# Transposed scan: the matmul pieces that fill a step's banks moved by half a step, two of them side by side

## The diff under test

`turn` is split into `turn_dtx` and `turn_bc`. In slot T, TensorE now makes one running sum and then at most one other piece, eight times: the third decay piece of step T+1 comes after the third sum, `turn_dtx` and the blocks' pieces after the fourth, `turn_bc` after the sixth, and the first two decay pieces, now of step T+2, side by side after the seventh. The numbers of the fills and what waits for them follow. The preparation of a block starts one slot earlier on ScalarE, GpSimd and TensorE, and on VectorE it stands in other places of the slot. ScalarE's own order within a step stays.

```diff
--- before.py
+++ after.py
@@ -278,12 +278,15 @@
     offset = lambda q: CH * (steps[q][1] - blocks[steps[q][3]][1])
 
 
-    done, n = {}, 0
+    fill_of, n = {}, 0
     for T in slots:
-        if valid(T + 1):
-            n += TILES
-            done[T + 1] = n
-        n += 2 * (T + 6 in first_of) + (T + 7 in first_of)
+        order = [(T + 1, 2)] if valid(T + 1) else []
+        order += [("dt", T + 7, 0), ("dt", T + 7, 1)] * (T + 7 in first_of) + [("rows", T + 8)] * (T + 8 in first_of)
+        order += [(T + 2, 0), (T + 2, 1)] if valid(T + 2) else []
+        for piece in order:
+            fill_of[piece] = n
+            n += 1
+    last_fill = lambda q: fill_of[q, 2] + 1
 
     with ExitStack() as ctx:
         sb = lambda name, shape, dt=F32: ctx.enter_context(nc.sbuf_tensor(name, shape, dt))
@@ -343,7 +346,9 @@
                 t, lo = i // 2, (i % 2) * L // 2
                 sp.dma_start(xs[:, t, lo:lo + L // 2], stage).then_inc(staged, 16)
             for k in (2, 3):
-                sp.wait_ge(filled, done[max(q for q in range(Q) if steps[q][0] == k - 2)])
+                last = max(q for q in range(Q) if steps[q][0] == k - 2)
+                sp.wait_ge(filled, last_fill(last))
+                sp.wait_ge(turned, last + 1)
                 for own, name in ((s.adiag, "adiag"), (s.x_bc, "x_bc"), (s.x_dt, "x_dt"), (s.wdt, "wdt")):
                     sp.dma_start(own[:, k % 2, :, :], d[name][:, k]).then_inc(weights_in[k % 2], 16)
                 for n in range(NB):
@@ -403,10 +408,10 @@
                                           start=True, stop=True)
                 mm.then_inc(filled, 1)
 
-            def turn(q):
-
-                k, c, b, n = steps[q]
-                off, x, half = offset(q), positions(n), slice(HALF * b, HALF * (b + 1))
+            def turn_dtx(q):
+
+                b, n = steps[q][2], steps[q][3]
+                off, half = offset(q), slice(HALF * b, HALF * (b + 1))
                 if q >= 2:
                     pe.wait_ge(r_done, NP * (q - 1))
                     pe.wait_ge(bc_copied, q - 1)
@@ -418,6 +423,12 @@
                 nc.tensor.matmul(ps_m[0:CH, q % 2, 0:EM], dtx[:, n % 2, b, at], s.ident[:, :], start=True, stop=True)
                 nc.tensor.matmul(ps_m[0:CH, q % 2, EM:E], dtx[half, n % 2, 2, at], s.ident[half, half],
                                  start=True, stop=True)
+
+            def turn_bc(q):
+
+                k, _, b, n = steps[q]
+                off, x, half = offset(q), positions(n), slice(HALF * b, HALF * (b + 1))
+                at = slice(off, off + CH)
                 bc, cols = ps_m[0:CH, q % 2, E:E + 2 * N], slice(2 * N * b, 2 * N * (b + 1))
                 nc.tensor.matmul(bc, x[:, b, at], s.x_bc[:, k % 2, b, cols], start=True, stop=False)
                 nc.tensor.matmul(bc, x[half, 2, at], s.x_bc[half, k % 2, 2, cols], start=False, stop=True).then_inc(turned, 1)
@@ -445,28 +456,30 @@
                                  s.ident[0:CH, 0:CH], start=True, stop=True).then_inc(y_back, 1)
 
             for T in slots:
-                for i in range(4):
-
-                    q, p = (T, 2 * i - 2) if i else (T - 1, NP - 2)
+                for i in range(NP):
+
+                    q, p = (T, i - 2) if i >= 2 else (T - 1, NP - 2 + i)
                     if valid(q):
                         running_sum(q, p)
-                        running_sum(q, p + 1)
                     if i == 0 and valid(T - 2):
                         turn_back(T - 2)
                     if i == 2 and valid(T + 1):
-                        turn(T + 1)
-                    elif valid(T + 1):
-                        decay_sums(T + 1, (0, 1, None, 2)[i])
-                if T + 6 in first_of:
-                    steps_of(first_of[T + 6], (0, 1))
-                    steps_of(first_of[T + 6], (2,))
-                if T + 7 in first_of:
-                    step_rows(first_of[T + 7])
+                        decay_sums(T + 1, 2)
+                    if i == 3 and T + 7 in first_of:
+                        steps_of(first_of[T + 7], (0, 1))
+                        steps_of(first_of[T + 7], (2,))
+                    if i == 3 and T + 8 in first_of:
+                        step_rows(first_of[T + 8])
+                    if i == 3 and valid(T + 1):
+                        turn_dtx(T + 1)
+                    if i == 6 and valid(T + 2):
+                        for j in range(2):
+                            decay_sums(T + 2, j)
+                    if i == 5 and valid(T + 1):
+                        turn_bc(T + 1)
 
         @block.scalar
         def _(act):
-            fills = 0
-
             def banks_of(f):
 
                 act.wait_ge(filled, f + 1)
@@ -476,7 +489,7 @@
 
                 if j == 0 and q >= 3:
                     act.wait_ge(h_done, NP * (q - 2))
-                at = banks_of(done[q] - TILES + j)
+                at = banks_of(fill_of[q, j])
                 return nc.scalar.activation(
                     phi[0:CH, q % 3, :, 64 * j:64 * (j + 1)].rearrange("p n (g e) -> p g n e", e=DG),
                     ps_s[0:CH, at:at + 2, :].rearrange("p g (n e) -> p g n e", e=DG), ACT.Exp, scale=-1.0)
@@ -524,20 +537,17 @@
                 if valid(q):
                     decay_of(q, 0)
                     decay_of(q, 1)
-                if T + 4 in first_of:
-                    log_of(first_of[T + 4])
+                if T + 5 in first_of:
+                    log_of(first_of[T + 5])
                 if valid(q):
                     gate_of(q, 0).then_inc(taken, 1)
                     gate_of(q, 1).then_inc(taken, 1)
                     gate_of(q, 2).then_inc(gated, 1)
                     decay_of(q, 2).then_inc(taken, 1)
-                    fills = done[q]
-                if T + 6 in first_of:
-                    softplus(first_of[T + 6], fills)
-                    fills += 2
                 if T + 7 in first_of:
-                    copy_rows(first_of[T + 7], fills)
-                    fills += 1
+                    softplus(first_of[T + 7], fill_of["dt", T + 7, 0])
+                if T + 8 in first_of:
+                    copy_rows(first_of[T + 8], fill_of["rows", T + 8])
 
         @block.gpsimd
         def _(pool):
@@ -598,16 +608,14 @@
                 if valid(T - 1):
                     fold(T - 1, 1)
                     rest_of(T - 1)
-                if T + 5 in first_of:
-                    softplus(first_of[T + 5], 0)
-                if T + 3 in first_of:
-                    softplus(first_of[T + 3], 2)
+                if T + 6 in first_of:
+                    softplus(first_of[T + 6], 0)
+                    softplus(first_of[T + 6], 1)
+                if T + 4 in first_of:
+                    softplus(first_of[T + 4], 2)
+                    softplus(first_of[T + 4], 3)
                 if valid(T):
                     fold(T, 0)
-                if T + 5 in first_of:
-                    softplus(first_of[T + 5], 1)
-                if T + 3 in first_of:
-                    softplus(first_of[T + 3], 3)
                 if T > 6 and T % 3 == 0 and T < 25:
                     permute(T // 3 - 3)
             pool.wait_ge(y_row, Q)
@@ -625,7 +633,7 @@
                 if t == 0:
                     dve.wait_ge(dt_ready, n + 1)
                     if n >= 2:
-                        dve.wait_ge(filled, done[last_step(n - 2)])
+                        dve.wait_ge(filled, last_fill(last_step(n - 2)))
                     if real < w:
                         prep.inc(v_.memset(cum[:, n % 2, :, real:w], 0.0))
                 a, out = dt[:, t, 0:real], cum[:, n % 2, t, 0:real]
@@ -667,7 +675,7 @@
 
                 b, g = steps[q][2], NP * q + p
                 if p == 0:
-                    dve.wait_ge(taken, done[q])
+                    dve.wait_ge(taken, last_fill(q))
                 dve.wait_ge(summed, g + 1)
                 for i, n in enumerate(pairs[p]):
                     ins = v_.scalar_tensor_tensor(hr[:, b, n, :], ps_sum[:, g % 2, i * E:(i + 1) * E],
@@ -700,21 +708,18 @@
             v_.memset(bcs[96:128, :, :], 1.0).then_inc(rows_set, 1)
             dve.wait_ge(rows_set, 2)
             for T in slots:
-                for i in range(4):
-                    q, p = (T, 2 * i - 4) if i >= 2 else (T - 1, 2 * i + 4)
-                    for j in range(2):
-                        if valid(q):
-                            states(q, p + j)
-                        if valid(T):
-                            inputs(T, 2 * i + j)
+                for i in range(NP):
+                    q, p = (T, i - 4) if i >= 4 else (T - 1, i + 4)
+                    if valid(q):
+                        states(q, p)
+                    if valid(T):
+                        inputs(T, i)
                     if i == 1 and valid(T - 2):
                         add_y(T - 2)
-                    if i == 3 and T + 3 in first_of:
-                        running_steps(first_of[T + 3], 0)
```

(8 more changed lines are left out.)

## The computation

```python
dlt = jax.nn.softplus(dlt)
dA = dlt[..., None] * A_log[None, :, :, None, :]
phi = jnp.exp(-jnp.cumsum(dA, axis=3))
dbx = dlt[..., None] * jnp.swapaxes(b, 2, 3)[:, :, None] * xs[..., None]
h = phi * jnp.cumsum(dbx / (phi + 1e-12), axis=3)
y = jnp.einsum('bkdln,bknl->bkdl', h, c) + Ds[None, :, :, None]
```

## Baseline

| what | value |
|---|---|
| median of 3 runs | 3383.17 us (3382.09 to 3385.25) |
| profiled execution, its span | 3380.55 us, 3378.7 us |
| busy over the span: TensorE, VectorE, ScalarE, GpSimd | 83%, 67%, 53%, 44% |
| busy between 1000 and 1400 us (inside the scan) | TensorE 343.50, VectorE 285.07, ScalarE 237.19, GpSimd 209.17 us of 400 |
| mean granted TensorE clock, whole run; 1000 to 1400 us | 0.82; 0.83 of full speed |

### One profiled run, no edit

One profiled execution on the slowest core, in us unless ns is written; L12 is line 12 of the kernel. 1 busy time (PEld: TensorE's weight loads), 2 busy tenths in 40 slices (PEclk: granted clock), 3 DMA queues, 4 the chain that ended last, 5 costly groups with the idle time before them and its releaser, 6 DMA issues. The chain is left out here.

```text
span 3378.7 us, 29792 instructions
## 1 busy us (share of the span) xinstructions
PE 2795.4 (83%) x8914; PEld 1411.2 (42%) x8914; DVE 2255.3 (67%) x5825; ACT 1805.3 (53%) x1826; POOL 1481.4 (44%) x955
## 2 busy tenths in 40 slices
PE   6688888888888888888888888888888868658996
PEld 3233334333333333333433333343333334338992
DVE  7477776676677777777776666677776646955336
ACT  2555555555566655556655555566555526442336
POOL 0355554544555554555554545555555434610001
PEclk9787788778788887888887787788877779878997
DMA  1000000000000000000000000000000010010210
GB/s 44 0 1 8 15 14 8 1 1 29 0 1 1 1 1 1 1 7 0 8 5 13 5 5 7 8 7 8 7 0 1 0 44 21 0 28 1 58 33 25
DMA packets 14469, 35.19 MB, mean 10 GB/s; under 512 B 3221, under 2 KB 9933, under 8 KB 13642
## 3 DMA queue, kind: packets, MB, share of 16 engines
q1 hardware_dynamic: 13682, 31.76, 3.4%
q0 software_dynamic: 464, 1.48, 0.1%
q10 hardware_dynamic: 168, 0.06, 0.0%
HBM read 27.82 MB, written 5.48 MB: 10 GB/s over the span
## 5 line engine op out<-in xcount | busy, mean ns | idle before, releaser
L433 PE MATMUL n_ps_sum<-n_hr,s_tri 128*128 128x384 f32 (+1 forms) x2432 | 1236.4, 631 | 261.6 <-DVE n_hr L673 261.3
L673 DVE SCALAR_TENSOR_TENSOR n_hr<-n_ps_sum,n_bcs,n_phi 128x192 f32<-128x192 f32 x2432 | 896.0, 410 | 375.4 <-PE n_ps_sum L433 371.9
L662 DVE SCALAR_TENSOR_TENSOR n_hr<-n_wgt,n_bcs,n_ps_m 127x192 f32<-127x192 f32 x2432 | 888.2, 407 | 308.8 <-ACT n_wgt L489 308.8
L480 ACT ACTIVATE n_phi<-n_ps_s 127x1024 f32<-127x1024 f32 x456 | 466.6, 1023 | 885.0 <-PE n_ps_s L380 883.3
L433 PEld LDWEIGHTS n_ps_sum<-n_hr,s_tri 128*128 128x128 f32 (+1 forms) x2432 | 475.0, 225 | 984.9 <-DVE n_hr L662 464.9
L380 PE MATMUL n_ps_s<-s_adiag,n_cum 32*127 32x512 f32 x1824 | 642.5, 789 | 52.2 <-ACT n_wgt L489 32.8
L558 POOL TENSOR_TENSOR n_quarter<-n_quarter,n_hr 127x768 f32<-127x768 f32 x152 | 274.7, 1807 | 935.5 <-DVE n_hr L673 935.5
L489 ACT ACTIVATE n_wgt<-n_ps_s,s_eps 127x1024 f32<-127x1024 f32 x456 | 491.2, 1111 | 208.2 <-PE n_ps_s L380 195.6
L555 POOL TENSOR_TENSOR n_quarter<-n_hr 127x768 f32<-127x768 f32 x152 | 275.2, 1811 | 308.6 <-DVE n_hr L673 292.0
L380 PEld LDWEIGHTS n_ps_s<-s_adiag,n_cum 32*127 32x127 f32 x1824 | 167.3, 225 | 310.0 <-issue 236.9
L559 POOL TENSOR_TENSOR n_quarter<-n_quarter,n_hr 127x768 f32<-127x768 f32 x152 | 286.1, 1882 | 11.9
(11 more groups left out here) (219 smaller groups left out, 3007.5 us busy)
## 6 DMA issues: line engine op xcount, KB each, us to landing
s_tw<-in_tw SPq DMA_DIRECT2D x8, 648.0 KB, 4.8
n_xs<-n_xb SPq DMA_DIRECT2D x6, 576.0 KB, 2.8
p_ti<-in_ti SPq DMA_DIRECT2D x8, 432.0 KB, 4.1
n_xb<-n_xs SPq DMA_DIRECT2D x6, 571.5 KB, 4.7
s_low<-n_xs SPq DMA_DIRECT2D x4, 571.5 KB, 4.1
f_x<-in_x SPq DMA_DIRECT2D x2, 864.0 KB, 8.2
g_x<-in_x SPq DMA_DIRECT2D x2, 864.0 KB, 11.7
c_x<-in_x SPq DMA_DIRECT2D x2, 864.0 KB, 7.6
```

Of the source, the lines that this page charges most:

```text
L433: nc.tensor.matmul(ps_sum[:, g % 2, 0:2 * E], s.tri[0:rows, k % 2, :], hr[0:rows, b, n0:n0 + 2, :].rearrange("p n e -> p (n e)"), start=Tr ...
L480: return nc.scalar.activation(phi[0:CH, q % 3, :, 64 * j:64 * (j + 1)].rearrange("p n (g e) -> p g n e", e=DG), ps_s[0:CH, at:at + 2, :].r ...
L662: ins = v_.scalar_tensor_tensor(hr[0:CH, b, n, :], wgt[0:CH, q % 2, n, :], bcs[0:CH, q % 3, n:n + 1], ps_m[0:CH, q % 2, 0:E], ALU.mult, AL ...
L673: ins = v_.scalar_tensor_tensor(hr[:, b, n, :], ps_sum[:, g % 2, i * E:(i + 1) * E], bcs[:, q % 3, N + n:N + n + 1], phi[:, q % 3, n, :], ...
```

## Forecast, written ahead of the run

Neither TensorE (86% busy) nor VectorE (71%) was full, each waiting for the other in turn; 175 us plus about a third of 355, together 295, less about 100 given back: 3383 - 195 = 3188, say 3190 us, range 3070 to 3320.

## Measured

Faster: a run takes 12.6% less time than it did.

| kernel | median us | ratio to the kernel before, 95% interval |
|---|---|---|
| before | 3384.21 (3382.09 to 3391.0) | |
| after | 2958.92 (2954.45 to 2961.81) | 0.8739 [0.8722, 0.8756] |

The change takes 425 us away, more than twice the 193 us of the prediction, and the time lies under the low end of its range (3070). The profiled execution has a span of 2958.2 us.

What follows compares the result with a forecast made beforehand.

Steps and rivals of the forecast that it cites:

- the pair of pieces: Transposed scan: decay fills j=0 and j=1 side by side on four row groups save about 175 us of TensorE time.
- two waits of VectorE: VectorE's waits for the third piece's gate, 281.1 us, mostly go; the scans' 74.3 us of waiting go.
- a denser TensorE will be granted less clock: Whole kernel: TensorE with fewer gaps gets a lower clock, giving back about 100 us.
- about a third: Share counted of VectorE's 355 us of waits, since the terms overlap and only the first counts where TensorE is the limit.
- 1.6 instead of 2.8 us: Decay fill per step: four row groups together cost about 1.6 us, saving 1.2 us a step.
- The wait before the step-size fills: TensorE's 79.1 us wait for ScalarE stays, since the second fill still needs the bank of the piece just ahead.
- about four sums earlier: Third decay piece of a step: filled this much earlier, so most of VectorE's 281.1 us of gate waits go.
- The way to slower: Four row groups do not overlap, VectorE runs dry before the last sum, clock 0.75: about 3430 us; slower 0.09.

## Afterwards

### Why the prediction was wrong

The direction was right and both mechanisms named were real; the sizes were off. It gave 193 us (3383 to 3190), as 175 for the pair of pieces, 118 for two waits of VectorE and 100 back for a lower clock; 425 us were measured (3384.2 to 2958.9). The two waits and the clock together were thus put at 18 us, and the third piece moved up (with the turn of the inputs) gave 254 us by itself.

**The main cause.** Two parts of the change carry its gain. The third decay piece of a step no longer stands last, so that ScalarE's gate is there before VectorE begins the next step: alone, with the turn of the inputs moved with it and all else as before, it took the kernel from 3383.4 to 3129.1 us. The first two decay pieces stand side by side on four row groups: alone, it took the kernel from 3383.4 to 3236.6 us. The two together, without the half step, the new rhythm or the earlier block preparation, gave 2926.1 us against 3391.9 before: more than the whole change. That is 65 us more than the two single gains, but the pair did not stand at the same place in both kernels, so it isn't shown that each makes the other worth more. Taken from the kernel after, the overlap costs 240 us (3198.4 against 2958.9).

**The step with the wrong sign: "a denser TensorE will be granted less clock", minus 100 us.** No kernel that was run was granted less clock than the one before (0.82): the means lie from 0.83 to 0.90. In the kernel after it rose to 0.88, and the running sums, the same 2432 matmul records, went from 1236.4 to 1152.2 us. The trace of the kernel before could have told it: where TensorE had stood still from 1542 to 1544 us, the clock fell to half soon after, and ahead of its 91 falls between 400 and 2400 us TensorE was idle 0.83 us of the second microsecond before, against 0.145 overall. With the third piece early alone, not one matmul fewer, TensorE's busy time fell from 2795.4 to 2575.5 us at a mean clock of 0.90; that is 220 of the 250 us between the two spans. VectorE's wait and TensorE's lower clock are one loss seen from two engines, and the prediction took a part of the wait and then subtracted for the clock. That holes bring the clock down is read from the traces; no run changed the holes and nothing else.

**The largest in us: "about a third" of VectorE's waits.** Of 355 us in waits for the gate and of the scans (281.1 + 74.3, counted from 200 to 2600 us), the prediction took 118. It discounted the rest, since where TensorE is the limit a wait would only change its name. In the kernel after, the gate's wait went from 308.8 to 0.1 us and the scans' from 109.6 to 20.1 over the whole run, while the wait for running sums didn't grow (371.9 to 347.7). With the third piece early alone 304 us of the gate's wait went (308.8 to 5.0), 37 came back as a wait for running sums, and the kernel gained 254: about five sixths came through, not a third. TensorE's side got shorter at the same time, by the clock in that kernel and by clock and overlap in the whole change. The scans' share was not tried alone; in the kernel with the two parts alone that wait grew from 109.6 to 159.8 us, and it was faster than the whole change all the same, so this wait isn't what made the difference.

**The overlap was the right mechanism, a little small.** "1.6 instead of 2.8 us", 175 us in all. The pair took 1.14 us at the full clock where one piece took 1.13, and the fills went from 642.5 to 403.3 us, 239 us. With the pair put back onto two row groups they took 574.0 us, so 171 of the 239 come with the overlap (at a mean clock of 0.88 with it and 0.83 without) and the other 68 with the rest of the change.

**The wait before the step-size fills** was said to stay at about 79 us. It fell from 81.9 to 39.0 us over the whole run, which is too small to matter. The third piece was said to be filled about four sums earlier; by the programs it is five, after the first running sum of step T instead of the sixth.

**The way to slower** (no overlap of four row groups, so VectorE runs dry before the last sum) didn't come: in the run that took the overlap away VectorE did wait more for running sums (347.7 to 527.1 us), but the kernel was still 5.5% faster than before.

**What stays open.** The kernel after without the overlap has fewer idle microseconds on TensorE than the one with the third piece early alone (456 against 554) and yet a lower clock (0.831 against 0.903); so the idle total doesn't set the clock. Between 400 and 2400 us it has fewer falls of the clock (58 against 71), but each lasts 13.7 us against 5.6; what keeps the clock down for longer wasn't found. Nor is it shown which part of the rest costs the 33 us by which the two parts alone are ahead. Their traces differ in VectorE's wait for running sums (174.8 against 347.7 us in the kernel after) and, the other way, in the scans' wait for GpSimd (159.8 against 20.1 us); TensorE's wait for a bank of the decay pieces is alike (99.4 against 88.5 us).

### What to carry to other kernels

Place a piece of work by who waits at the end of its chain: the last matmul piece of a step that still needs an activation ahead of the next step's first instruction cost 254 us where it stood, and moving it (with the turn of the inputs) added no instruction. Read the granted clock against what TensorE did just before: if falls follow holes, removing a wait can raise the clock too, and one shouldn't take a loss of clock off its worth. Here 304 us of wait removed gave 254 us, so a wait isn't worth more than its length either: the clock is part of how TensorE keeps up, not a second gain. When an experiment on order moves an instruction, look at who consumes its result: putting back the rhythm of two sums cost 284 us (2958.9 to 3242.9), of which 206 went when VectorE's adding of the turned-back result was moved along (3036.6).

### What the runs showed of the hardware that was not expected

- Four matmuls with 32 rows each on four row groups cost the same as two: 8 records in 1.14 us against 4 records in 1.13 us, at the full clock and with 512 columns each in f32.
- The same amount of TensorE work (8914 records) cost 2795.4 us in one order and 2575.5 us in another, at mean granted clocks of 0.82 and 0.90.
- A fall of the clock outlasts the hole ahead of it: in the kernel before it lasted 9.1 us in the mean of 91 falls, and in the row shown TensorE had stood still from 1542 to 1544 us.
- How long the clock stays down differs more between kernels than how often it falls: 71 falls of 5.6 us with the third piece early, 58 falls of 13.7 us in the kernel after without the overlap.
